# A four-layer graph network on one core: the third layer as one loop with projections kept feature-major, and plain puts in place of accumulating ones

**Profiler page.** The page is one execution under the profiler, slowest core; times in us unless marked ns, Lnnn a source line. Parts: engine busy times, 40 slices in busy tenths (PEclk is TensorE's granted clock), DMA queues, the critical chain, the costliest instruction groups (busy, mean ns, idle before and its releaser), DMA issues. The chain is left out here.

```text
span 1812.1 us, 19174 instructions
## 1 busy us (share of the span) xinstructions
PE 1317.2 (73%) x5238; PEld 958.7 (53%) x5238; DVE 928.7 (51%) x2616; ACT 531.4 (29%) x1095; POOL 1048.0 (58%) x790
## 2 busy tenths in 40 slices
PE   6967966999799999999565555542998935336652
PEld 3755744666566666666354444432565624335542
DVE  6848953444544444444254444423666596424563
ACT  2423332333233333333132222211434300036200
POOL 7328556873376555200168888887556018865387
PEclk8988987999899999999866777765778855557655
DMA  8974334544354444443234444343212004422044
GB/s 273 278 208 85 43 41 124 141 141 140 100 147 148 145 144 143 145 143 108 75 60 61 60 60 59 61 48 71 57 47 59 9 3 45 47 62 62 9 47 46
DMA packets 176485, 169.64 MB, mean 94 GB/s; under 512 B 111240, under 2 KB 137141, under 8 KB 176437
## 3 DMA queue, kind: packets, MB, share of 16 engines
q0 software_dynamic: 120832, 54.07, 19.5%
q1 hardware_dynamic: 47553, 107.89, 19.1%
q10 hardware_dynamic: 8051, 7.14, 1.3%
HBM read 84.12 MB, written 88.01 MB: 95 GB/s over the span
## 5 line engine op out<-in xcount | busy, mean ns | idle before, releaser
L1203 PE MATMUL nn_p_o<-nn_w,nn_hid 128*128 128x256 f32 x1248 | 282.0, 384 | 9.6 <-ACT nn_hid L1136 9.6
L1185 PE MATMUL nn_p_h<-nn_h_t,nn_w 128*128 128x512 f32 (+1 forms) x640 | 278.8, 589 | 0.9 <-DVE nn_h_t L1097 0.9
L1203 PEld LDWEIGHTS nn_p_o<-nn_w,nn_hid 128*128 128x128 f32 x1248 | 235.7, 191 | 48.6 <-issue 16.8
L2064 POOL DMA_INDIRECT out_x<-a_rows,a_idx x80 | 175.7, 2197 | 77.2 <-issue 76.0
L1185 PEld LDWEIGHTS nn_p_h<-nn_h_t,nn_w 128*128 128x128 f32 x640 | 121.4, 192 | 135.5 <-issue 133.2
L1304 POOL DMA_INDIRECT out_x<-rl_rows,rl_put_idx x80 | 159.5, 1993 | 28.3 <-issue 26.3
L1557 POOL DMA_INDIRECT as_x<-out_x,as_idx x80 | 112.4, 1405 | 64.0 <-issue 34.6
L625 POOL DMA_INDIRECT agg<-em_rows,em_put_idx x40 | 85.2, 2130 | 87.6 <-issue 81.1
L119 POOL DMA_DIRECT2D token<-ident x16 | 8.9, 562 | 214.7 <-POOLq L85 150.6
L1112 DVE TENSOR_TENSOR nn_x<-nn_x,nn_p_o 128x512 f32<-128x512 f32 x80 | 54.9, 687 | 146.0 <-PE nn_p_o L1203 141.8
L374 POOL DMA_INDIRECT rec_by_node<-rc_c_out,rc_c_idx x80 | 95.7, 1196 | 57.3 <-POOL rc_c_idx L368 28.0
(11 more groups left out here) (259 smaller groups left out, 2604.2 us busy)
## 6 DMA issues: line engine op xcount, KB each, us to landing
agg<-nn_x SPq DMA_DIRECT2D x5, 4000.0 KB, 50.7
nn_x<-in_x SPq DMA_DIRECT2D x39, 512.0 KB, 5.2
nn_agg<-agg SPq DMA_DIRECT2D x39, 512.0 KB, 6.8
x_by_node<-nn_x SPq DMA_DIRECT2D x39, 512.0 KB, 3.0
out_x<-nn_x SPq DMA_DIRECT2D x39, 512.0 KB, 7.4
em_ef_t<-in_edge_attr_t ACTq DMA_DIRECT2D x10, 500.0 KB, 9.6
rc_got<-node_table,rc_idx POOLq DMA_INDIRECT x80, 3.5
rec_by_node<-rc_c_out,rc_c_idx POOLq DMA_INDIRECT x80, 4.4
```

Of the source, the lines that this page charges most:

```text
L1185: mm = pe.matmul(p_h[k][:, 0:n], w1[:, c, k * P:(k + 1) * P], h_t[:, b, c, 0:n], start=(c == 0), stop=(c == DC - 1))
L1203: mm = pe.matmul(p_o[c][:, jj, :], hid[:, b, k, j * P:(j + 1) * P], w2[:, k, :], start=(k == 0), stop=(k == HC - 1))
L2064: pool.indirect_dma_start(out[:, :], IOA(idx[:, b, j:j + 1], 0), rows[:, b, j, :], None, bounds_check=N - 1, oob_is_err=False, compute_op= ...
```

**Starting point.**

| what | value |
|---|---|
| time, median of 3 runs | 1812.7 us (1810.97 to 1813.52) |
| the profiled execution: its own time, its span | 1814.58 us, 1812.1 us |
| busy share PE, DVE, ACT, POOL | 73%, 51%, 29%, 58% |
| granted TensorE clock, mean of the span | 0.805 |
| HBM read, written | 84.12 MB, 88.01 MB |

**Computes.**

```python
def _L0(h, edge_feat):
    e = _mlp2(edge_feat, We1, be1, We2, be2)
    out_h = segment_sum(relu(h[src] + e), dst)
    return _mlp2((1.0 + eps[0]) * h + out_h, Wn1, bn1, Wn2, bn2)

def _L1(h):                       # both directions: 10,000 records
    w = alpha[rel, 0]
    support = h @ weight
    out = segment_sum(w[:, None] * support[col], row)
    out = out + segment_sum(w[:, None] * support[row], col)
    return out + bias

def _L2(h):                       # 8 heads of 32
    p = (h @ W.T).reshape(n, H, D)
    alpha = einsum('ehd,hd->eh', p[src], a_src) + einsum('ehd,hd->eh', p[dst], a_dst)
    enc = relu(edge_attr @ edge_W.T + edge_b).reshape(-1, H, D)
    alpha = alpha + sum(enc * p[dst], axis=-1)
    alpha = where(alpha >= 0, alpha, 0.2 * alpha)
    ex = exp(alpha - segment_max(alpha, dst)[dst])
    attn = ex / maximum(segment_sum(ex, dst)[dst], 1e-10)
    return segment_sum(p[src] * attn[..., None], dst) + bias

def _L3(h):                       # 4 heads, 64 features
    messages = (h @ W_forward.T)[src] * direction[:, 0:1] + (h @ W_reverse.T)[src] * direction[:, 1:2]
    scores = leaky_relu(einsum('ef,hf->eh', messages, attn_forward[0]), 0.2)
    ex = exp(scores - scores.max(axis=0))
    norm = ex / (segment_sum(ex, dst)[dst] + 1e-10)
    return stack([segment_sum(messages * norm[:, k:k + 1], dst) for k in range(H)], axis=1)

x = x + _L0(relu(layernorm(x)));  x = x + _L1(relu(layernorm(x)))
x = x + _L2(relu(layernorm(x)));  x = x + _L3(relu(layernorm(x)))
```

**Change tried.** The records by node carry their own node's index too. While the node network runs, GpSimd reads them into SBUF (`Sorted`), and as soon as the nodes of a part are stored it gathers the own row of every record into SBUF (`x_own`). x after the first layer is written over `agg0` and to the output, as before to `x1_by_node` and to the output. The relation layer adds its sums to the own rows in SBUF, puts the rows to the output by plain indirect DMAs, and also stores every row in order of the records in a new buffer `xc`, from where the third layer reads it by position. Its loops are unrolled.

The third layer is one loop over ten groups. Projections are computed with features on the partitions, so the sum over a head's features is a matmul with a matrix of ones. The maximum of a run is a running maximum carried by a scan; earlier sums are scaled by exp(old maximum - new maximum) in the scan that sums. Weights of a head are spread over its 32 partitions by DMAs from one partition. The result is turned back, added to the destination's row and stored in `xc`; no row of this layer goes to the output. The fourth layer reads from `xc`, adds the row of `xc` to its result and puts it to the output by plain DMAs.

```diff
 class Records:
-        pool.wait_ge(self.c_put[b], t.round(2) * 32)
-        pool.tensor_copy(self.c_out[:, b, :, :].rearrange("p s c -> p (s c)"),
-                         self.rec[:, bass.ds(t.g, 1), RD:RD + 2 * RC].rearrange("p t c -> p (t c)"))
...
+    def put_by_node(self, pool):
+        for t in range(self.NT):
+            for s in range(2):
+                col = RD + s * RC
+                pool.indirect_dma_start(self.rec_c[:, :], IOA(self.rank[:, t, 1 + s:2 + s], 0),
+                                        self.rec[:, t, col:col + RC], None, bounds_check=self.rec_c.shape[0] - 1,
+                                        oob_is_err=False).then_inc(self.c_put, 16)
+        pool.wait_ge(self.c_put, 32 * self.NT)
 def node_network
+            C.take(pool, rec_c, ROWS, NG)
+            per = R.NT * G // C.NT
+            for q in range(C.NT // G):
+                up_to = pool.value_load(C.need[TE - 1:TE, q * G + G - 1:q * G + G], min_val=1, max_val=NG)
+                pool.wait_ge(stored, up_to)
+                pool.sem_inc(taken, 1)
+                for j in range(G):
+                    i = q * G + j
+                    pool.indirect_dma_start(C.x_own[:, i, :], None, agg0[:, :], IOA(C.own[:, i:i + 1], 0),
+                                            bounds_check=N - 1, oob_is_err=False).then_inc(C.own_in, 16)
+                R.put_by_dst(pool, range(q * per, (q + 1) * per))
 def relation_layer
+            for t in steps:
+                sp.wait_ge(rows_ready, t.g * 2 + 2)
+                sp.dma_start(rows_of(xc, t.g, G, TE), C.x_own[:, t.g * G:(t.g + 1) * G, :]).then_inc(kept, 16)
...
-                    pool.indirect_dma_start(out[:, :], IOA(put_idx[:, t.slot(4), j:j + 1], 0),
-                                            rows[:, t.slot(2), j, :], None, bounds_check=N - 1, oob_is_err=False,
-                                            compute_op=ALU.add).then_inc(put[t.slot(4)], 16)
+                    pool.indirect_dma_start(out[:, :], IOA(C.put[:, i:i + 1], 0), C.x_own[:, i, :], None,
+                                            bounds_check=N - 1, oob_is_err=False).then_inc(put, 16)
...
+            def add_own(t):
+                for c in range(2):
+                    i = t.g * G + 2 * c
+                    dve.wait_ge(o_mm, t.g * 2 + c + 1)
+                    dve.tensor_tensor(C.x_own[:, i:i + 2, :], C.x_own[:, i:i + 2, :], p_o[c][:, :, :], ALU.add) \
+                       .then_inc(rows_ready, 1)
-def attention_scores(nc, K, A, V, out):
+def attention_layer(nc, K, A, V, xc):
+                if t >= 2:
+                    store(t - 2)
+                sp.wait_ge(ex_ready, t + 1)
+                sp.wait_ge(run_ready, 2 * t + 2)
+                for k in range(NHEAD):
+                    at = k % HP * DH
+                    sp.dma_start(wide[at:at + DH, k // HP, :, :].rearrange("p a e -> p (a e)"),
+                                 pair_e[k:k + 1, :, :].rearrange("h a e -> h (a e)").unsqueeze(1).to_broadcast([1, DH, 2 * GE])) \
+                        .then_inc(wide_in, 16)
+                sp.wait_ge(rden_ready, t + 1)
+                sp.wait_ge(mean_ready, 2 * t)
+                for k in range(NHEAD):
+                    at = k % HP * DH
+                    sp.dma_start(wide_r[at:at + DH, k // HP, :], rden[k:k + 1, :].unsqueeze(1).to_broadcast([1, DH, GE])) \
+                        .then_inc(wide_r_in, 16)
+            def products(t):
+                for c in range(DC):
...
+                    dve.scalar_tensor_tensor(out=prod[:, c, :], in0=enc[:, c, :], scalar=a_dst[:, c:c + 1],
+                                             in1=p_dst[c][:, 0:GE], op0=ALU.add, op1=ALU.mult).then_inc(enc_scaled, 1)
+                for c in range(DC):
...
+                    dve.scalar_tensor_tensor(out=prod[:, c, :], in0=proj[:, t % 2, c, :], scalar=a_src[:, c:c + 1],
+                                             in1=prod[:, c, :], op0=ALU.mult, op1=ALU.add).then_inc(prod_ready, 1)
+            def weigh(t):
...
+                    dve.tensor_tensor(m[:, c, :], proj[:, b, c, :], wide[:, c, 1, :], ALU.mult).then_inc(m_ready, 1)
...
+                    dve.tensor_tensor_scan(run[:, b, c, :], wide[:, c, 0, :], m[:, c, :], run[:, 1 - b, c, GE - 1:GE],
+                                           ALU.mult, ALU.add).then_inc(run_ready, 1)
...
+                    dve.tensor_tensor(mean[:, c, :], run[:, b, c, :], wide_r[:, c, :], ALU.mult) \
+                       .then_inc(mean_ready, 1)
+            def softmax(t):
...
+                dve.tensor_tensor_scan(most[:, b, 1:GE + 1], fence[:, b, :], score[:, :], most[:, 1 - b, GE:GE + 1],
+                                       ALU.add, ALU.max).then_inc(most_ready, 1)
...
+            def sums(t):
...
+                dve.tensor_tensor_scan(den[:, b, :], pair_e[:, 0, :], pair_e[:, 1, :], den[:, 1 - b, GE - 1:GE],
+                                       ALU.mult, ALU.add).then_inc(den_ready, 1)
...
+                dve.tensor_scalar(rden[:, :], den[:, b, :], 1e-10, None, ALU.max).then_inc(den_held, 1)
+                dve.wait_ge(den_held, t + 1)
+                dve.reciprocal(rden[:, :], rden[:, :]).then_inc(rden_ready, 1)
...
+            for t in range(NG + 2):
+                if t >= 2:
+                    add_up(t - 2, 0)
+                if t < NG:
+                    products(t)
+                if t >= 2:
+                    add_up(t - 2, 1)
+                if 1 <= t <= NG:
+                    weigh(t - 1)
+                if t + 2 < NG:
+                    shift(t + 2)
+                if t < NG:
+                    softmax(t)
+                if t + 2 < NG:
+                    norm.scales(dve, t + 2, t % 2)
+                if t < NG:
+                    sums(t)
+            for t in range(NG):
+                if t + 1 < NG:
+                    border(t + 1)
+                for c in range(DC):
+                    encode(t, c)
+                    project(t, c)
+                if t + 1 < NG:
+                    attributes(t + 1)
+                    keep_turned(t + 1)
+                if t + 2 < NG:
+                    norm.root(act, t + 2, t % 2)
+                act.wait_ge(s_mm, t + 1)
+                if t >= 1:
+                    act.wait_ge(score_ready, t)
+                act.copy(raw[:, :], p_s[:, 0:GE]).then_inc(raw_ready, 1)
+                exponents(t)
+                if t + 2 < NG:
+                    rows(t + 2)
-def attention_sums(nc, K, V, name, NHEAD, per_head, guard, out):
+def message_sums(nc, K, V, name, NHEAD, guard, xc, out):
...
+                for c in range(2):
+                    dve.wait_ge(x3_in[b], t.round(2) * 16)
+                    dve.wait_ge(rows_scaled, t.g * 2 + c + 3)
+                    dve.tensor_tensor(rows[:, b, 2 * c:2 * c + 2, :], rows[:, b, 2 * c:2 * c + 2, :],
+                                      x3[:, b, 2 * c:2 * c + 2, :], ALU.add).then_inc(rows_ready, 1)
...
-                                            bounds_check=N - 1, oob_is_err=False,
-                                            compute_op=ALU.add).then_inc(put[b], 16)
+                                            bounds_check=N - 1, oob_is_err=False).then_inc(put[b], 16)
 def gnn
+        ctx_own.close()
+        reuse_signals(nc, K)
+        attention_layer(nc, K, A, V, xc)
+        ctx_c.close()
+        reuse_signals(nc, K)
```

More of the change, by code:

```diff
@@ L216, in __init__ @@
         self.placed = sem("placed")
[L217 to L220, removed]
+        self.d_put = sem("d_put")
+        self.c_put = sem("c_put")
         self.passed = sem("passed")
@@ L336, in places @@
         dve.tensor_copy(rc(CS + C_PEER), node[:, 0, :])
+        dve.tensor_copy(rc(CD + C_OWN), node[:, 0, :])
+        dve.tensor_copy(rc(CS + C_OWN), node[:, 1, :])
         dve.tensor_copy(rc(CD + C_W), pick[:, 0, :])
[L338 to L352, removed]
@@ new lines, in put_by_dst, with __init__, sb, take @@
+    def put_by_dst(self, pool, tiles):
+        for t in tiles:
+            pool.indirect_dma_start(self.rec_d[:, :], IOA(self.rank[:, t, 0:1], 0), self.rec[:, t, 0:RD], None,
+                                    bounds_check=self.rec_d.shape[0] - 1, oob_is_err=False).then_inc(self.d_put, 16)
+    def end_by_dst(self, pool):
+        pool.wait_ge(self.d_put, 16 * self.NT)
+class Sorted:
+    def __init__(self, nc, ctx, ctx_own, rows):
+        def sb(name, shape, dt):
+            return ctx.enter_context(nc.sbuf_tensor(f"so_{name}", shape, dt, side="right"))
+        self.NT = rows // TE
+        self.rec = sb("rec", [TE, self.NT, RC], F32)
+        self.own = sb("own", [TE, self.NT], I32)
+        self.peer = sb("peer", [TE, self.NT], I32)
+        self.put = sb("put", [TE, self.NT], I32)
+        self.need = sb("need", [TE, self.NT], I32)
+        self.x_own = ctx_own.enter_context(nc.sbuf_tensor("so_x_own", [TE, self.NT, D], F32, side="right"))
+        self.rec_in = nc.alloc_semaphore("so_rec_in")
```

(235 more changed lines are left out.)

631 lines of the change are left out of this document (266 added, 365 removed).

**Effect.** Slower: a run takes 14.6% more time than it did.

| | before | after |
|---|---|---|
| time, median of 4 runs | 1811.84 us (1808.07 to 1813.52) | 2075.62 us (2074.0 to 2078.61) |
| ratio, 95% interval | | 1.1461 [1.1438, 1.1484] |
| span of the profiled execution | 1812.1 us | 2072.3 us |
| busy share PE, DVE, ACT, POOL | 73%, 51%, 29%, 58% | 62%, 47%, 27%, 46% |

The kernel became slower by 264 us, or 14.6%. Every engine's share fell, and no engine's busy time grew by more than 47 us (VectorE's, from 928.7 to 975.3 us), so most of the new time is waiting.

A forecast was written before the change was run, and what follows sets the result against it. GpSimd's queue of indirect DMAs was taken to set the pace around the relation layer. 1812.7 - 52 + 10 + 8 - 7 + 6 = 1778 us, with a range of 1730 to 1818 us.

The forecast's parts named there:

- the price of the broadcasts: Third layer: broadcasts by DMA from one partition, counted with the handovers within an expected 33 us a group.
- 8 us of handovers: Third layer, per group: handovers to ScalarE's square root and exponential, with broadcasts, taking about 25 us to 33 us.
- The term of the third layer: Third layer as one loop of ten groups: 375 us in all against 367 us before, +8 us.
- 45 to fill and drain: Third layer's loop: 45 us to fill and drain, on top of 330 us for the ten groups.
- The strongest way to the other side: Third layer: handovers and broadcasts stretch a group to 38 us, layer 425 us, kernel near 1840 us; slower 0.15.
- -52 was forecast: Relation layer: 80 accumulating puts become plain, 64 us less issue time on GpSimd, of which 52 us were counted.
- the 12 us held back for TensorE and VectorE: Relation layer: 52 us counted instead of 64, as TensorE and VectorE stand close behind and VectorE receives additions.
- +10 was forecast: End of the node network: the last few gathers of own rows wait for the last store, about +10 us.
- 7 forecast: Fourth layer: its puts become plain too, but VectorE soon takes over as the limit, -7 us.
- The reciprocal of 500 values: Third layer, VectorE: a few us likely, estimated from a row of 0.30 us for 32 or 16 elements a partition.
- The two barriers' 6 us: Whole kernel: two more barriers cost about +6 us.

**Why the prediction was wrong.**

**The main cause: 32 reads of one SBUF partition at 27 GB/s.** The new third layer spreads each head's weights and reciprocals from one partition to 32 by 16 transfers a group. The weights, 1.02 MB, take 37.4 us to land, and VectorE waits 33.6 us a group on average for weights and reciprocals (one of the ten groups took 65.5 us in all). With the transfers left out, and constants in place of the weights, the kernel takes 1747 us instead of 2076; with the same number of transfers and rows but a quarter of the bytes 1745 us; with the same transfers reading the rows from HBM it takes 1753.7 us (1748.1 to 1757.9, 0.966 of the kernel before); with the same transfers from SBUF to SBUF, each row read from its own partition (and holding a constant), 1753.1 us, and one transfer lands after 2.6 us instead of 16.8. These times, three of them of single runs, are not told apart from each other. So it is neither the loop's order, nor the number of transfers, nor their targets, nor SBUF as a source. By the Trainium skill's page "SBUF — State Buffer", section "Door 1: The DMA port swizzle", a transfer whose partitions are 0 to 3 reaches one port and ran at 27.6 GB/s at 1 MiB. The trace agrees: one transfer, whose source is a single partition among 0 to 7, is issued every 4.7 us, which is 27 GB/s. That the port is what limits, and not the partition itself, no run here separates.

**The step that failed: the price of the broadcasts.** The prediction named these transfers, and then let a group take 33 us, 25 us of VectorE and 8 us of handovers, as if they landed in time. It had no row for a transfer whose source is one partition. The term of the third layer, +8 us, measured +332 us.

**The rest of that estimate came out in size, partly by luck.** Without the slow reads a group takes 32.2 to 33.2 us. VectorE is busy 23.5 us a group, where 25 were forecast. Its other 9.6 us in a group (the run with a quarter of the bytes) answer to the forecast's 8 us of handovers to ScalarE, but only 3.2 us of them are waits for ScalarE; 6.4 us end when TensorE's projection of the destination does, which the forecast did not name. With the source in HBM the layer takes 372.3 us where 375 were forecast, ten groups of 33 and 45 to fill and drain. There the filling took 64 us up to the first spread, and the last two steps only 26 to 27 us, so these two misses nearly cancelled.

**The strongest way to the other side was named with too little weight.** It gave "38 us a group if handovers and broadcasts stretch it", 1840 us, with a chance of 0.15 for slower; the mechanism was there, the size of it came from no row. The range ended at 1818 us, below this rival's own time. With the rows read from HBM the kernel's 1753.7 us lie inside the range of 1730 to 1818, so the price of the broadcasts alone put it outside.

**The other terms held.** Plain puts issue in 1.24 us where accumulating ones took 1.99: the relation layer fell from 334.7 to 270.1 us, -64.6 where -52 was forecast. GpSimd's puts with the gaps before them account for 57.8 us of that (187.8 before, 130.0 after), and the 12 us held back for TensorE and VectorE were not lost. The relation layer begins 10.5 us later, as the gathers of own rows run on after the node network; +10 was forecast. The fourth layer gained 18.0 us, 7 forecast: its puts' mean fell from 2.19 to 1.55 us, 25.6 us over the 40 of them, and GpSimd's waits for VectorE between them grew from 0.6 to 10.8 us. VectorE did begin to limit, as forecast, but took back less. The reciprocal of 500 values was rightly guessed at a few us (3.27). The two barriers' 6 us lie inside the stage times and were not measured by themselves.

**What the new third layer is worth without its fault.** Nothing that these runs show: 372.3 us in the loop with the source in HBM, 366.8 us in the kernel before, and 367.1 us in the run that kept the old third and fourth layer (1762.1 us in all). By the stage times, the gain against the kernel before comes from the relation layer and the fourth layer; that the plain puts make it is read from GpSimd's rows, and no run changed the puts alone.

**What to carry to other kernels.**

A transfer that repeats one SBUF partition's row over many partitions is priced by all the bytes that it writes, over a source rate that was about 27 GB/s here (rows of 4,000 bytes, partitions 0 to 7), not by the rate of ordinary transfers; a detour through HBM cost one store-and-wait of 2 to 3 us a time and took a transfer's landing from 16.8 to 3.0 us. In a forecast, a transfer of a kind that no row of the trace shows is an open price: the range has to hold its bad case, with bytes counted at the source as well as at the target. A queue that takes long to issue, or DMA engines that look busy, may only be held up: a run with a quarter of the bytes told the two apart.

**What the runs showed of the hardware that was not expected.**

The DMA engines' busy share was 0.93 while they moved 34 GB/s, and 0.95 while they moved 278 GB/s. SyncE's queue took 26.1 us to issue eight transfers that read one partition each, and 3.55 us for the same eight from HBM, so a slow source blocks the issuing queue too: in the changed kernel the eight reciprocal transfers could not begin before the eight of the weights had been issued. Repeated reads are not slow everywhere: 25 reads of each row, spread over 80 partitions, moved 227 GB/s together (under 3 GB/s a partition), and 32 reads of a row in HBM landed after 3.0 us.
